# Layer norms merged into one chain and GpSimd's products shifted by half a unit, in a signature, attention and expert kernel

### Which function is being tuned?

```python
# tok: running signature of depth 4 of a path (16 batches, 749 steps, 8 channels), times W
def step(levels, v):
    e = [v]
    for k in range(1, 4):
        e.append(_outer(e[-1], v) / (k + 1))
    new = []
    for k in range(4):
        acc = levels[k] + e[k]
        for i in range(k):
            acc = acc + _outer(levels[i], e[k - 1 - i])
        new.append(acc)
    return tuple(new), jnp.concatenate(new, axis=-1)      # 8 + 64 + 512 + 4096 values
...
h = sigs @ W.T + b                                        # (16, 749, 128)
# attention on the norm of h
x = _layernorm(h)
K = jnp.einsum('bnd,ed->bne', x, W_attn)
attn = jax.nn.softmax(jnp.einsum('bqd,bkd->bqk', x, K) + causal_mask, axis=-1)
h = h + x + jnp.einsum('bqk,bkd->bqd', attn, K)
# experts on the norm of h: 16 experts, the two likeliest per row, each gelu(x w1 + b1) w2 + b2
h = h + _L0_ffn_ref(_layernorm(h), router_w, router_b, w1, b1, w2, b2)
```

### What does the change do?

The two chains of the norms become one over twelve columns (h of batch b-1 and h1 of batch b-2), with one power on GpSimd; VectorE waits for that power at the start of step 1. All six tiles of x2 and the copy of K out of psO move from VectorE to ScalarE. GpSimd's hc is now hb + x1 in place of a copy of hb, and so waits for x1; the attention's result is added to it in one instruction instead of two. The level 3 products wait for c2_ready in place of pk_lo, and are issued as two pairs in the last step of a half batch and two in the first step of the next. Scatters, scans, splits and level 2 change their places in `body`. Not shown below: the declarations of the semaphores, a memset of `stats`, and the waits for x2_upper, which go.

```diff
-        st1 = sb("st1", [P, T, 6])
-        st2 = sb("st2", [P, T, 6])
-        mhalf = sb("mhalf", [P, T])
-        nw1 = sb("nw1", [P, 6, T])
-        nw2 = sb("nw2", [P, 6, T])
+        stats = sb("stats", [P, 2 * T, 6])
+        mhalf = sb("mhalf", [P, 2 * T])
+        nw = sb("nw", [P, 6, 2 * T])
...
-            def products2(n):
-
-                pool.wait_ge(v_in, 16 * 7 * (n + 1))
-                after(pool, a2_ready, n)
-                after(pool, c2_ready, n)
-                g.tensor_tensor(p1[:, 0:U], b1i[:], vj[:], ALU.mult)
-                g.tensor_tensor(q1[:, 1:U + 1], g1i[:], vj[:], ALU.mult)
-                g.tensor_tensor(half2[:], a1i[:], vj[:], ALU.mult).then_inc(p1_ready, 1)
-
-            def products3(n):
-
-                pool.wait_ge(pk_lo, n + 1)
-                pool.wait_ge(vk_in, 16 * 2 * (n + 1))
-                after(pool, a3_ready, 4 * n)
-                for q in range(4):
-                    g.tensor_tensor(p3[:, q, 0:U], c2[:], vk[:, q, :], ALU.mult)
-                    ins = g.tensor_tensor(q3[:, q, 1:U + 1], e2[:], vk[:, q, :], ALU.mult)
-                    if q % 2:
-                        ins.then_inc(p3_ready, 1)
-
-            def power_of(n, var_ready, nw, power):
-
-                pool.wait_ge(var_ready, n + 1)
-                g.tensor_tensor(nw[:, 3, :], nw[:, 2, :], mhalf[:], ALU.pow).then_inc(power, 1)
+            def products2(n, part):
+
+                if part == 0:
+                    pool.wait_ge(v_in, 16 * 7 * (n + 1))
+                    after(pool, a2_ready, n)
+                    after(pool, c2_ready, n)
+                    g.tensor_tensor(p1[:, 0:U], b1i[:], vj[:], ALU.mult)
+                    g.tensor_tensor(q1[:, 1:U + 1], g1i[:], vj[:], ALU.mult)
+                else:
+                    g.tensor_tensor(half2[:], a1i[:], vj[:], ALU.mult).then_inc(p1_ready, 1)
+
+            def products3(n, q):
+
+                if q == 0:
+                    pool.wait_ge(c2_ready, n + 1)
+                    pool.wait_ge(vk_in, 16 * 2 * (n + 1))
+                    after(pool, a3_ready, 4 * n)
+                g.tensor_tensor(p3[:, q, 0:U], c2[:], vk[:, q, :], ALU.mult)
+                ins = g.tensor_tensor(q3[:, q, 1:U + 1], e2[:], vk[:, q, :], ALU.mult)
+                if q % 2:
+                    ins.then_inc(p3_ready, 1)
+
+            def power_of(r):
+
+                pool.wait_ge(ln_var, r + 1)
+                g.tensor_tensor(nw[:, 3, :], nw[:, 2, :], mhalf[:], ALU.pow).then_inc(ln_power, 1)
             def save_h(a):
                 pool.wait_ge(h_ready, T * a + T)
+                pool.wait_ge(x1_ready, a + 1)
+                pool.wait_ge(x1_upper, a + 1)
                 after(pool, attended, a * 4)
-                g.tensor_tensor(hc[:], hb[:], zero1[:, 0:1].unsqueeze(2).broadcast_to([P, T, D]), ALU.add)\
-                    .then_inc(h_saved, 1)
+                g.tensor_tensor(hc[:], hb[:], x1, ALU.add).then_inc(h_saved, 1)
...
-                later = b == B - 1
-                if tok:
-                    products3(2 * b + 1)
-                if att:
-                    power_of(b - 1, x1_var, nw1, x1_power)
-                    save_h(b - 1)
-                if fin:
-                    power_of(b - 2, x2_var, nw2, x2_power)
-                if tok and not later:
-                    products2(2 * b + 2)
-                if out_:
-                    rows_ready(b - 3)
-                    for m in range(T):
-                        scatter(b - 3, m)
-                if tok and not later:
-                    products3(2 * b + 2)
-                    products2(2 * b + 3)
-
-            products2(0)
-            products3(0)
-            products2(1)
+                for i in range(T):
+                    n, s = 2 * b + 1 + i // 3, i % 3
+                    this, ahead = tok and n < UNITS, tok and n + 1 < UNITS
+                    if this and s == 0:
+                        products3(n, 2)
+                        products3(n, 3)
+                    if i == 0 and (att or fin):
+                        power_of(b - 1)
+                    if ahead and s == 1:
+                        products2(n + 1, 0)
+                    if i == 1 and att:
+                        save_h(b - 1)
+                    if ahead and s == 1:
+                        products2(n + 1, 1)
+                    if out_ and i == 1:
+                        rows_ready(b - 3)
+                    if out_ and 1 <= i <= 3:
+                        scatter(b - 3, 2 * i - 2)
+                        scatter(b - 3, 2 * i - 1)
+                    if ahead and s == 2:
+                        products3(n + 1, 0)
+                        products3(n + 1, 1)
+
+            for part in range(2):
+                products2(0, part)
+            for q in range(4):
+                products3(0, q)
+            for part in range(2):
+                products2(1, part)
+            for q in range(2):
+                products3(1, q)
             body(0, True, False, False, False)
...
                 if i == 0:
                     after(act, h_saved, b)
-                    after(act, x1_ready, b)
-                    after(act, x1_upper, b)
                 a_.activation(hb[:, i, :], psS[:, 0:P], ACT.Copy).then_inc(h_ready, 1)
-            def upper_of(n, scaled, src, dst, nw, done):
-
-                act.wait_ge(scaled, n + 1)
-                for i in range(NORM_DVE, T):
-                    ins = a_.activation(dst[:, i, :], src[:, i, :], ACT.Identity, bias=nw[:, 5, i:i + 1],
-                                        scale=nw[:, 3, i:i + 1])
+            def norm_of(r, src, dst, at, tiles, done):
+
+                act.wait_ge(ln_scale, r + 1)
+                for i in tiles:
+                    ins = a_.activation(dst[:, i, :], src[:, i, :], ACT.Identity, bias=nw[:, 5, at + i:at + i + 1],
+                                        scale=nw[:, 3, at + i:at + i + 1])
                 ins.then_inc(done, 1)
...
                 a_.activation(kT[:], psW[:, 0:T * P], ACT.Copy)
-                a_.activation(kk[:, 4:6, :], psW[:, T * P:(T + 2) * P], ACT.Copy).then_inc(k_ready, 1)
+                a_.activation(kk[:, 4:6, :], psW[:, T * P:(T + 2) * P], ACT.Copy)
+                a_.activation(kk[:, 0:4, :], psO[:].rearrange("p (k e) -> p k e", e=D), ACT.Copy).then_inc(k_ready, 1)
...
-                    if prep and i % 3 == 1:
-                        a3_upper(n, hh, 0)
                     if fin and i == 0:
                         pT_copy(f, 3)
                     if att and i == 0:
                         h_of(a, T - 1)
                     if i == 1:
                         if att:
-                            upper_of(a, x1_scale, hb, x1, nw1, x1_upper)
+                            norm_of(b - 1, hb, x1, 0, range(NORM_DVE, T), x1_upper)
                         if tok:
                             h_of(b, 0)
                         if fin:
-                            upper_of(f, x2_scale, h1, x2, nw2, x2_upper)
+                            norm_of(b - 1, h1, x2, T, range(T), x2_ready)
                         if att:
                             x1T_copy(a)
                     if i == 2:
                             pT_copy(a, i - 3)
                         if fin and i == 3:
                             router_exp(f)
-                        if fin and i == 4:
-                            xrow_copy(f)
                         if att:
                             exp_of(a, i - 2)
-                    if prep and i % 3 == 1:
-                        a3_upper(n, hh, 1)
+                        if fin and i == 5:
+                            xrow_copy(f)
+                    if prep and i % 3 < 2:
+                        a3_upper(n, hh, i % 3)
...
-            def var_of(n, chain, stats, src, rest, nw, var_ready):
-
-                link = Link(dve, chain, n * N_LN, 4)
-                for i in rest:
-                    ins = d.bn_stats(stats[:, i, :], src[:, i, :])
+            def var_of(b, att, fin):
+
+                a, f, r = b - 1, b - 2, b - 1
+                after(dve, x1_upper, min(r, B))
+                after(dve, x2_ready, f)
+                if att:
+                    dve.wait_ge(h_ready, T * a + T)
+                    for i in (T - 2, T - 1):
+                        ins = d.bn_stats(stats[:, i, :], hb[:, i, :])
+                    dve.wait_ge(st1_done, (T - 2) * (a + 1))
+                if fin:
+                    dve.wait_ge(attended, 4 * f + 4)
+                    for q in GROUPS[-1]:
+                        ins = d.bn_stats(stats[:, T + q, :], h1[:, q, :])
+                    dve.wait_ge(st2_done, 3 * f + 3)
+                link = Link(dve, ch_ln, r * N_LN, 4)
                 link(ins)
                 me, m2e, mo, m2o = (stats[:, :, c] for c in (1, 2, 4, 5))
                 mean, dif, var = (nw[:, c, :] for c in range(3))
                 d.tensor_scalar(mean, mean, 0.5, None, ALU.mult)
```

(134 more changed lines are left out.)

### Where does the old version spend its time?

The page is one execution under the profiler, slowest core; times in us unless marked ns, Lnnn a source line. Parts: engine busy times, 40 slices in busy tenths (PEclk is TensorE's granted clock), DMA queues, the critical chain, the costliest instruction groups (busy, mean ns, idle before and its releaser), DMA issues. The chain is left out here.

```text
span 1771.2 us, 31019 instructions
## 1 busy us (share of the span) xinstructions
PE 1442.6 (81%) x8599; PEld 1240.9 (70%) x8600; DVE 1294.8 (73%) x3783; ACT 580.6 (33%) x1431; POOL 988.7 (56%) x868
## 2 busy tenths in 40 slices
PE   0689879898798987989879898796289899889981
PEld 0578767676676766767667677675189888888881
DVE  4697888888889889888897888964466566655660
ACT  2112312222132222322222222222067565555660
POOL 2654444638356373463744647413557777777774
PEclk9999989999899999999999999997589999999996
DMA  6521211212112221121311212013334444444442
GB/s 205 173 58 56 64 49 53 70 49 77 50 56 63 57 81 48 54 73 47 82 50 51 75 45 82 18 58 101 95 61 71 61 66 62 65 62 65 67 62 28
DMA packets 115411, 120.00 MB, mean 68 GB/s; under 512 B 15757, under 2 KB 106090, under 8 KB 115178
## 3 DMA queue, kind: packets, MB, share of 16 engines
q1 hardware_dynamic: 74554, 84.50, 16.9%
q0 software_dynamic: 37664, 27.29, 10.8%
q10 hardware_dynamic: 3088, 6.98, 1.3%
HBM read 80.14 MB, written 38.58 MB: 67 GB/s over the span
## 5 line engine op out<-in xcount | busy, mean ns | idle before, releaser
L547 POOL DMA_INDIRECT out<-yr,destu x218 | 345.3, 1584 | 138.4 <-issue 67.4
L478 POOL TENSOR_TENSOR p<-c,vk 128x384 f32<-128x384 f32 x128 | 129.8, 1014 | 460.6 <-DVE pk L804 460.6
L1202 PE MATMUL psM<-w4h,a3l 128*128 128x512 f32 x768 | 336.3, 438 | 47.0 <-DVE a3l L822 47.0
L1202 PE MATMUL psM<-w4l,a3h 128*128 128x512 f32 x768 | 317.1, 413 | 0.0
L1202 PE MATMUL psM<-w4h,a3h 128*128 128x512 f32 x768 | 316.2, 412 | 0.0
L498 POOL DMA_INDIRECT sorted_x<-xrow,posu x192 | 202.4, 1054 | 59.2 <-issue 55.8
L839 DVE SCALAR_TENSOR_TENSOR dyp<-psM,v_all,dyp 128x128 f32<-128x128 f32 x576 | 164.7, 340 | 80.6 <-PE psM L1207 80.6
L1202 PEld LDWEIGHTS psM<-w4h,a3l 128*128 128x128 f32 x768 | 154.7, 201 | 77.1 <-issue 47.4
L620 ACT ACTIVATE wide_f<-psW,negmax 128x128 f32<-128x128 f32 (+2 forms) x96 | 60.3, 632 | 371.3 <-DVE negmax L905 371.3
L1202 PEld LDWEIGHTS psM<-w4h,a3h 128*128 128x128 f32 x768 | 153.4, 200 | 38.3
L1202 PEld LDWEIGHTS psM<-w4l,a3h 128*128 128x128 f32 x768 | 154.8, 202 | 29.6
(11 more groups left out here) (231 smaller groups left out, 3190.8 us busy)
## 6 DMA issues: line engine op xcount, KB each, us to landing
vk<-path_rows SPq DMA_DIRECT2D x64, 384.0 KB, 5.0
xg<-sorted_x SPq DMA_DIRECT2D x112, 132.0 KB, 2.1
w_all<-w SPq DMA_DIRECT2D x2, 4096.0 KB, 15.2
vj<-path_rows SPq DMA_DIRECT2D x32, 192.0 KB
b1i<-path_rows SPq DMA_DIRECT2D x64, 96.0 KB
g1i<-path_rows SPq DMA_DIRECT2D x64, 96.0 KB
a1i<-path_rows SPq DMA_DIRECT2D x64, 96.0 KB
out<-h SPq DMA_DIRECT2D x16, 320.0 KB
```

Of the source, the lines that this page charges most:

```text
L478: g.tensor_tensor(p3[:, q, 0:U], c2[:], vk[:, q, :], ALU.mult)
L547: g.indirect_dma_start(out=out, out_offset=bass.IndirectOffsetOnAxis(ap=destu[:, k, s:s + 1], axis=0), in_=yr[:, k, s * D:(s + 1) * D], in ...
L1202: t_.matmul(o, left, right[:, q, cols], start=first, stop=False)
```

### How fast was the old version?

| | |
|---|---|
| time, median of 3 runs | 1774.22 us (1765.88 to 1775.3) |
| profiled execution: its own time, span | 1773.05 us, 1771.2 us |
| busy over the span | PE 1442.6 (81%), DVE 1294.8 (73%), ACT 580.6 (33%), POOL 988.7 (56%) |
| busy from 230 to 1120 us (890 us) | PE 773.91, PEld 633.06, DVE 755.03, ACT 223.78, POOL 475.25; granted clock 0.94 |
| busy from 1180 to 1771 us (591 us) | PE 455.44, DVE 326.48, ACT 291.43, POOL 386.26; granted clock 0.89 |

### Faster or slower?

The kernel now needs 3.0% more time.

The changed kernel takes 1822.94 us (median of 4 runs, 1821.63 to 1825.57) against 1770.89 us: a ratio of 1.030, 95% interval 1.026 to 1.033. It is slower by 52 us, where 1700 us had been forecast.

A forecast was written before the change was run, and what follows sets the result against it. TensorE was taken to set the first stage's pace, held up by VectorE for x1 and dy. Saving 5.5 us per batch over some fourteen batches gives 77 us, less a little for clock: 1774 less 74 is 1700 us, range 1665 to 1745.

The forecast's parts named there:

- The products, moved by half a unit, end before the norm chain: First stage, GpSimd: level 3 products end before the norm chain, whose short VectorE instructions should fall towards 0.2 us.
- the 5.5 us that the whole change was to save: First stage: TensorE's shorter waits for x1 and dy together save 5.5 us per batch, over some fourteen batches.
- The dy wait falls from 3.3 to 2 us per batch, the x1 wait from 5.4 to 1: First stage, TensorE's two waits for VectorE: x1 falls from 5.4 to about 1 us per batch, dy from 3.3 to about 2.
- the 74 us forecast: Whole kernel: 77 us saved in the first stage, less a little for the clock; 1774 less 74 gives 1700 us.
- VectorE sheds 8 us per batch: First stage: one norm run less saves up to 4.9 us, moved sums and copies 3.8; about 8 of 62 us per batch.
- The named way to the other side: x1 behind both norms and power, second a3 copy behind x1 transposes: TensorE waits 1 us more per batch; slower, chance 0.05.
- A little less for a lower granted clock when TensorE idles less: First stage, TensorE: less idling lowers the granted clock, taking a little off the 77 us saving.

### Why was the prediction wrong?

The forecast was 1700 us; the change measured 1822.94 us against 1770.89 us.

**The main cause.** VectorE's dy add (the sum of two SBUF tiles that gives dy), on which TensorE waits, takes 8.2 us in place of 0.3 once in each of eleven of the sixteen batches: it is held by eight level 3 products (GpSimd's multiplications of level 2 by the path) that run straight behind a scatter. A tiny GpSimd instruction and a wait for it, put between that scatter and the products with all else as changed (the break, from here on), took the kernel from 1822.9 to 1733.7 us. Writing dy by an instruction that reads PSUM and one SBUF tile gave 1717.7 us, while on the kernel before the same rewrite gave 1791 us against 1773. Letting only four products run ahead made the hold 4.4 us and the time 1774.9 us.

A hold reaches TensorE in two ways. Per batch of the first stage TensorE was busy 64.0 us and waited 9.8 us in the kernel before, 65.6 and 11.5 us in the changed kernel, and 63.5 and 7.0 us with the break. Of the 6.6 us per batch between the last two, 4.5 us are thus waits and 2.1 us longer busy time; over thirteen batches that is 86 of the 89 us.

**The products, moved by half a unit, end before the norm chain.** This was right for the chain's instructions ahead of the power, GpSimd's step in the middle of it: the second sum fell from 808 to 174 ns. Two behind it stayed at 0.9 to 1.0 us, beside level 2 products. The step that failed was to stop there, with nothing charged for the products in their new place. They take 8 us wherever they stand, and I asked only what they would leave, not what they would now meet. They met the dy add in the third of the six steps of a batch, and without the hold the batches are 6.6 us shorter on average, more than the 5.5 us that the whole change was to save. The shift alone, on the kernel before, gave 1803.4 us against 1770.

**An instruction of VectorE loses at most the rest of one product.** The prediction does not say it, but rests on it, from rows in which stretched instructions averaged 0.5 to 0.8 us. It holds for runs that begin after a wait, not for those that follow a scatter with their waits already met. In the kernel before the dy add never took over 0.9 us between 300 and 1100 us, so its rows could not have shown the 8 us. What could be read there is that the dy add was already being stretched, to a mean of 473 ns from 292.

**The dy wait falls from 3.3 to 2 us per batch, the x1 wait from 5.4 to 1.** TensorE's wait for dy rose from 36.8 to 57.3 us in 800 us, 5.5 us per batch of 77.1 us; the one for x1 fell from 59.4 to 36.6 us, 3.5 per batch. A third wait, for a ScalarE copy, rose from 10.3 to 25.4 us. With the break in, the batches come every 70.5 us in place of 73.8, and the waits are 38.3 us for dy, 30.4 for x1 and 10.4 for ScalarE; the first two are 3.4 and 2.7 us per batch. Without the hold the change is thus worth 3.3 us per batch and 37 to 40 us in all (1733.7 us against 1770.9, and against 1773.4 in a later measurement), half of the 74 us forecast; the terms for both waits were too hopeful even there. By its own terms the sum was 5.7 us per batch and not 5.5, which changes little.

**VectorE sheds 8 us per batch.** Its busy time per batch went from 62.6 to 61.7 us in the changed kernel, and to 56.9 us with the break (busy time of 800 us over the batches in it). The missing 2.3 us are at least in part the scans, which the moved products now meet: those without a carry, four per batch in level 3, averaged 963 ns in the kernel before and 1773 ns with the break (a scan is VectorE's running sum of the products).

**The named way to the other side**, x1 behind both norms and the power, priced at 1790 us, is not what happened. VectorE does wait 24.1 us for the power in 800 us, but the x1 wait got shorter, TensorE shows no wait for an a3 copy, and the kernel with the break keeps that whole chain and is 2.3% faster than the kernel before. The range of 1665 to 1745 us would hold the kernel with the break; nothing in it allowed for the hold.

**A little less for a lower granted clock when TensorE idles less.** It went the other way. Between 300 and 1100 us the granted clock was 0.94 in the kernel before, 0.91 in the changed kernel, where TensorE waited more, and 0.95 with the break, where it waited less. After a hold, in which TensorE had waited 4.67 and then 1.79 us, the clock stood at its lower level (0.50 of full speed, 1.2 GHz) for 10.2 us, and a matmul of 0.39 us took 0.63 us. So the clock is a part of the loss that follows from the hold, not a cause beside it. Waiting is not all that sets it: the kernel before with dy written by a single sum had the waits of the kernel before, and a clock of 0.91.

**Open.** Why the start of the run decides is not shown. The runs show that it does: behind a scatter, with the products' waits met beforehand, a VectorE instruction with two SBUF inputs was held to the run's end whether it came before the first product or in the middle; a run that began after a wait let such instructions in between products, even where that wait ended during the scatter and the run followed it without a gap. In the kernel in which all products wait for the dy add, both happened in the same place: a scan in the middle of the run took 1.4 us where the wait had ended during the scatter, and 4.6 us in the one batch where it had ended before. The tiny instruction of the break itself followed the scatter directly, with nothing to wait for, and the dy add ahead of it still took 292 ns. Which part of GpSimd or of the port makes the difference was not separated.

### What carries over to other kernels?

When work on GpSimd is moved, list the VectorE instructions that it will now run beside, and look first for those with two SBUF inputs on the path that TensorE waits for. Look at the longest of a group, not only its mean: 1515 ns on average was 293 ns as a rule and 8.2 us once in most batches. Keep long runs of GpSimd arithmetic from following a scatter directly, or write the critical tile by an instruction that reads PSUM and one SBUF tile.

### What did the runs show of the hardware?

- A VectorE instruction with two SBUF inputs was held through a whole run of GpSimd products: 4.43 us for four, 8.23 us for eight, 11.08 us for eleven, each when the run followed a scatter and its waits had been met before.
- Runs of the same products that began after a real wait held it for the current product only (0.93 to 0.97 us for instructions that take 0.17 us alone), and one tiny instruction with a wait was enough to turn the first case into the second: a scan in the middle of the run took 1.6 us in place of being held 3.9 us to its end.
- The VectorE instruction that reads PSUM and one SBUF tile (L847 of the changed kernel) took 333 to 352 ns, beside the same products as without them.
- A VectorE instruction with one SBUF input (a tensor_scalar on 6 columns, in the kernel before) was stretched as well, from 0.17 to 0.94 us.
- The holding goes both ways: with a scan let in, a GpSimd product took 1.68 us in place of 1.01.
- After TensorE had waited 4.67 and then 1.79 us, its granted clock was 0.50 for 10.2 us, and a matmul of 0.39 us took 0.63 us.
